# Softmax denominators in attention: a matmul with ones that gives them in the output's own layout, in place of denominators carried beside the values and two transposes

**Profile.** How to read it: one execution, slowest core, us unless ns; L and a number is a source line. 1 busy time by engine, 2 the same in 40 slices (tenths; PEclk the granted TensorE clock), 3 DMA queues, 4 the chain that set the end, 5 groups by cost and what they waited for, 6 DMA issues and landing times. The chain is left out here.

```text
span 3056.6 us, 60356 instructions
## 1 busy us (share of the span) xinstructions
PE 2838.4 (93%) x23998; PEld 2134.6 (70%) x23998; DVE 2095.7 (69%) x6103; ACT 1175.9 (38%) x2059; POOL 984.5 (32%) x1024
## 2 busy tenths in 40 slices
PE   8997999999899879897999999999999997899798
PEld 5665766566566656576888888888888885666464
DVE  5766356110376789665999899999989996667534
ACT  5654211222367679554222222222222221665532
POOL 1332000133233222000444444444444444233355
PEclk9999999999999999998999999999999997999899
DMA  4011220234401000402120000000000001100076
GB/s 142 30 43 33 58 70 21 71 95 129 124 29 43 16 12 1 148 19 93 61 72 5 5 5 5 5 6 5 5 5 5 5 5 55 48 30 29 22 240 208
DMA packets 112677, 152.91 MB, mean 50 GB/s; under 512 B 14608, under 2 KB 92688, under 8 KB 112016
## 3 DMA queue, kind: packets, MB, share of 16 engines
q1 hardware_dynamic: 100608, 126.89, 12.4%
q0 software_dynamic: 10752, 21.11, 2.7%
q10 hardware_dynamic: 1040, 1.05, 0.1%
HBM read 102.76 MB, written 46.27 MB: 49 GB/s over the span
## 5 line engine op out<-in xcount | busy, mean ns | idle before, releaser
L2226 POOL TENSOR_TENSOR pk_hisig<-pk_hihot,pk_sigs 128x512 f16<-128x512 f16 x512 | 520.2, 1043 | 664.9 <-DVE pk_hihot L2502 663.4
L2324 PE MATMUL pk_ps<-X,dw_downT 128*128 128x256 f32 x2048 | 480.6, 386 | 0.0
L2370 PE MATMUL pk_ps<-ew_up,pk_act_h 128*128 128x256 f32 x2048 | 461.4, 384 | 1.7 <-DVE pk_act_h L2490 1.7
L2370 PEld LDWEIGHTS pk_ps<-ew_up,pk_act_h 128*128 128x128 f32 x2048 | 390.6, 192 | 57.6 <-issue 2.0
L2324 PEld LDWEIGHTS pk_ps<-X,dw_downT 128*128 128x128 f32 x2048 | 381.1, 191 | 60.1 <-issue 14.8
L2234 ACT ACTIVATE pk_act_h<-pk_ps 128x512 f32<-128x512 f32 x256 | 152.8, 597 | 546.6 <-PE pk_ps L2324 546.6
L2503 DVE TENSOR_TENSOR pk_lohot<-pk_iota_h,pk_ps 128x1024 f16<-128x1024 f16 x256 | 310.2, 1212 | 0.0
L686 DVE TENSOR_REDUCE a_mx<-a_ps_s 128x8 f32<-128x1024 f32 x192 | 226.3, 1221 | 117.7 <-PE a_ps_s L517 103.5
L343 ACT ACTIVATE a_pT<-a_ps_s 128x512 f32<-128x512 f32 x384 | 197.8, 605 | 122.4 <-PE a_ps_s L534 122.3
L2490 DVE TENSOR_TENSOR pk_act_h<-pk_act_h,pk_ps 128x512 f32<-128x512 f32 x256 | 171.3, 679 | 61.3 <-PE pk_ps L2354 61.3
L444 POOL TENSOR_TENSOR X<-a_y,a_tmp 128x256 f32<-128x256 f32 x96 | 69.8, 727 | 407.8 <-ACT a_y L349 406.4
(11 more groups left out here) (419 smaller groups left out, 5175.0 us busy)
## 6 DMA issues: line engine op xcount, KB each, us to landing
ro_w<-in_L_W SPq DMA_DIRECT2D x16, 1024.0 KB, 7.3
sent<-pk_zero SPq DMA_DIRECT2D x3, 3072.0 KB, 11.0
mo_xb<-sent SPq DMA_DIRECT2D x36, 256.0 KB, 4.3
made<-mo_yb SPq DMA_DIRECT2D x36, 256.0 KB, 3.8
i_ctx_t<-in_ctxT SPq DMA_DIRECT2D x16, 512.0 KB, 3.6
i_side<-in_side SPq DMA_DIRECT2D x16, 512.0 KB, 4.7
row_dram<-sh_row SPq DMA_DIRECT2D x8, 512.0 KB, 3.0
sum_dram<-sh_new SPq DMA_DIRECT2D x8, 512.0 KB, 2.9
```

The costliest lines, as they stand in the source:

```text
L2226: ins = pool.tensor_tensor(hisig[:, buf, n, :, :, :], hi, sig2.broadcast_to([P, TP, 2, ECH]), ALU.mult)
L2324: ins = pe.matmul(hid.bank(f"h{c}")[:, j * 2 * P:(j + 1) * 2 * P], downT[:, k, e * P:(e + 1) * P], XT[:, p, k, :], start=(k == 0), stop=(k ...
L2370: ins = pe.matmul(tail.bank("y")[:, 0:D], act_h[:, p % 2, c, s * P:(s + 1) * P], up[:, c, :], start=(c == 0), stop=(c == ECH - 1))
```

**Timings so far.**

- median of 3 runs: 3057.18 us (3054.99 to 3058.42)
- the profiled execution: own time, span: 3058.42 us, 3056.6 us
- busy share of the span: TensorE, VectorE, ScalarE, GpSimd: 93%, 69%, 38%, 32%
- mean granted TensorE clock: 0.978
- attention stages, us from the start: 41 to 289, 820 to 1070, 2607 to 2860
- TensorE busy in these: 223.8 of 248, 224.0 of 250, 229.5 of 253 us
- VectorE busy in these: 176.8, 177.6, 173.8 us
- TensorE idle before line 534, all 96 tiles: 59.2 us, all for VectorE's maxima (line 686)
- VectorE on one tile (from 157.5 us): maxima, turning (line 701), reciprocal, add of maxima, multiply (line 708), turning back: 2.36, 0.70 to 0.71, 0.25, 0.69, 0.41, 0.45 us
- VectorE idle before the maxima of that tile: 1.63 us

**Computes.**

```python
def attention(x, ctx, tau, delta, Wq, bq, Wk, bk, Wv, bv, Wo, bo):   # D = 256, H = 16, DK = 16
    qh, kh, vh = heads(layernorm(x) @ Wq.T + bq), heads(ctx @ Wk.T + bk), heads(ctx @ Wv.T + bv)
    s = einsum('blhe,bshe->bhls', qh, kh) * tau + delta
    a = softmax(s / sqrt(DK), axis=-1)
    out = einsum('bhls,bshd->blhd', a, vh).reshape(B, L, D)
    return x + out @ Wo.T + bo
```

**Change tried.** The values' weights hold zeros where they held ones: 16 columns of one head's values and 16 of zeros, at the left for one head and at the right for the other, so that two matmuls add up to 32 rows with the outputs of two heads. A new tile `ones` of the same pattern gives, with sixteen more matmuls, the sums in the same layout in the other half of the same PSUM bank. VectorE inverts all 128x256 sums straight from PSUM and multiplies the outputs by them into `oT`; there is no transpose. `o_taken` is now signalled by that multiply, behind the addition of the maxima, and is also what the output rows wait for.

```diff
@@ -219,6 +219,7 @@
         bk4 = sb("bk4", [P, 2, KC])
         bvw = sb("bvw", [P, KC, P])
         bo2 = sb("bo2", [P, D])
+        ones = sb("ones", [P, 3 * DK])
         ctx_t, side = (inputs.at[n] for n in ("ctx_t", "side"))
         xn = sb("xn", [P, G, D])
         xnT = sb("xnT", [P, KC, GT])
@@ -228,9 +229,7 @@
         v = sb("v", [P, 2, G * HEADS // 2, 3 * DK])
         pT = sb("pT", [P, HEADS, P])
         mx = sb("mx", [P, 2, 5, 32])
-        turned = sb("turned", [P, 2 * D])
-        rden = sb("rden", [P, HEADS])
-        rows_o = sb("rows_o", [P, D])
+        rden = sb("rden", [P, D])
         oT = sb("oT", [P, 2, KC, P])
         y = sb("y", [P, 2, D])
         tmp = sb("tmp", [P, 2, D])
@@ -253,8 +252,7 @@
         s_full, max_ready = sem("s_full"), sem("max_ready")
         z_full, max_added = sem("z_full"), sem("max_added")
         p_full, p_taken = sem("p_full"), sem("p_taken")
-        o_full, o_taken, den_ready = sem("o_full"), sem("o_taken"), sem("den_ready")
-        turned_back = sem("turned_back")
+        o_full, den_ready, o_taken = sem("o_full"), sem("den_ready"), sem("o_taken")
         y_full, y_taken, tmp_ready, x_ready = sem("y_full"), sem("y_taken"), sem("tmp_ready"), sem("x_ready")
         row_link = sem("row_link")
         stats_link, stats_ready = sem("stats_link"), sem("stats_ready")
@@ -544,7 +542,7 @@
                     ins = pe.transpose(ps_z[:, f * P:(f + 1) * P], mx_flat[:, lo:lo + P], ident[:, :])
                 ins.then_inc(z_full, 1)
 
-            def values_over_sums(t):
+            def values_and_sums(t):
                 g, u = t // G, t % G
                 s = g % 2
                 pe.wait_ge(p_taken, 4 * t + 4)
@@ -556,14 +554,17 @@
                     for e in range(2):
                         half = e * DK
                         for r in range(4):
-                            dst = ps_o[32 * r:32 * r + 32, c * D:(c + 1) * D].rearrange("p (b e n) -> p b e n", e=2, n=32)
-                            ins = pe.matmul(dst[:, :, e, :], v[:, s, u * HEADS // 2 + 4 * c + r, half:half + 32],
-                                            pT[:, 4 * r + 2 * c + 1 - e, :].rearrange("p (b n) -> p b n", n=32),
-                                            start=True, stop=True, skip_group_check=True)
+                            pe.matmul(ps_o[32 * r:32 * r + 32, c * P:(c + 1) * P],
+                                      v[:, s, u * HEADS // 2 + 4 * c + r, half:half + 32], pT[:, 4 * r + 2 * c + 1 - e, :],
+                                      start=(c == 0 and e == 0), stop=(e == 1), skip_group_check=True)
+                        for r in range(4):
+                            ins = pe.matmul(ps_o[32 * r:32 * r + 32, D + c * P:D + (c + 1) * P],
+                                            ones[:, half:half + 32], pT[:, 4 * r + 2 * c + 1 - e, :],
+                                            start=False, stop=(e == 1), skip_group_check=True)
                 ins.then_inc(o_full, 1)
 
             def output_rows(t):
-                pe.wait_ge(turned_back, t + 1)
+                pe.wait_ge(o_taken, t + 1)
                 if t:
                     pe.wait_ge(y_taken, t)
                 for k in range(KC):
@@ -619,7 +620,7 @@
                 if t + 1 < TILES:
                     scores(t + 1)
                 if t:
-                    values_over_sums(t - 1)
+                    values_and_sums(t - 1)
                 first_filler(g, u)
                 turned_scores(t)
                 if t + 1 < TILES:
@@ -659,7 +660,7 @@
                 queries(0, c, s_banks[2 + c])
             if not late_rows:
                 offsets()
-            pe.wait_ge(zero_ready, 2)
+            pe.wait_ge(zero_ready, 4)
             pe.wait_ge(k_taken, 2)
             scores(0)
             pe.wait_ge(bo_taken, 1)
@@ -672,7 +673,7 @@
                 if t == 1:
                     columns_taken(1, 1)
                 tile(t // G, t % G)
-            values_over_sums(TILES - 1)
+            values_and_sums(TILES - 1)
             for t in (TILES - 2, TILES - 1):
                 output_rows(t)
 
@@ -694,24 +695,16 @@
                 dve.tensor_tensor(q, ps_z[:, 0:2 * P].rearrange("p (f a n) -> p f a n", f=2, a=1).broadcast_to(each), q,
                                   ALU.add).then_inc(max_added, 1)
 
-            blocks = turned[:, :].rearrange("p (b a n) -> p b a n", a=4, n=DK)
-
-            def turn_sums(t):
+            def divide(t):
                 dve.wait_ge(o_full, t + 1)
-                dve.transpose(turned[:, :], ps_o[:, :]).then_inc(o_taken, 1)
-                dve.wait_ge(o_taken, t + 1)
-                dve.reciprocal(rden[:, :].rearrange("p (b e) -> p b e", e=2), blocks[:, :, 1:3, 0]).then_inc(den_ready, 1)
+                dve.reciprocal(rden[:, :], ps_o[:, D:2 * D]).then_inc(den_ready, 1)
 
             def divided(t):
-                ratios = rows_o[:, :].rearrange("p (b e n) -> p b e n", e=2, n=DK)
-                dve.wait_ge(den_ready, 2 * t + 1)
-                dve.tensor_tensor(ratios, blocks[:, :, 0:4:3, :],
-                                  rden[:, :].rearrange("p (b e a) -> p b e a", e=2, a=1).broadcast_to([P, 8, 2, DK]),
-                                  ALU.mult).then_inc(den_ready, 1)
                 if t >= 2:
                     dve.wait_ge(y_full, t - 1)
-                dve.wait_ge(den_ready, 2 * t + 2)
-                dve.transpose(oT[:, t % 2, :, :].rearrange("p k n -> p (k n)"), rows_o[:, :]).then_inc(turned_back, 1)
+                dve.wait_ge(den_ready, t + 1)
+                dve.tensor_tensor(oT[:, t % 2, :, :], ps_o[:, 0:D].rearrange("p (k n) -> p k n", k=KC),
+                                  rden[:, :].rearrange("p (k n) -> p k n", k=KC), ALU.mult).then_inc(o_taken, 1)
 
             def row_stats(t):
                 link = Tally(row_link, t, 2)
@@ -724,7 +717,7 @@
                 if t + 1 < TILES:
                     maxima(t + 1)
                 if t:
-                    turn_sums(t - 1)
+                    divide(t - 1)
                 if t + 1 < TILES:
                     add_maxima(t + 1)
                 if t:
@@ -774,7 +767,10 @@
 
             if not arrival:
                 scales_of(0)
-            dve.memset(v[:, :, :, DK:2 * DK], 1.0).then_inc(zero_ready, 1)
+            dve.memset(v[:, :, :, DK:2 * DK], 0.0).then_inc(zero_ready, 1)
+            ones_v = ones[:, :].rearrange("p (a b) -> p a b", a=3)
+            dve.memset(ones_v[:, 1, :], 0.0).then_inc(zero_ready, 1)
+            dve.memset(ones_v[:, 0:3:2, :], 1.0).then_inc(zero_ready, 1)
             dve.memset(mx_flat, 0.0).then_inc(zero_ready, 1)
             if arrival and arrival.x_first:
                 first_rows()
@@ -797,12 +793,12 @@
             dve.tensor_tensor(bo2[:, :], ps_y[:, 0:D], bo[:, :], ALU.add).then_inc(bo_taken, 1)
             if arrival:
                 scales_of(1)
-            dve.wait_ge(zero_ready, 2)
+            dve.wait_ge(zero_ready, 4)
             maxima(0)
             add_maxima(0)
             for t in range(TILES):
                 tile(t // G, t % G)
-            turn_sums(TILES - 1)
+            divide(TILES - 1)
             divided(TILES - 1)
             for t in range(TILES - 3, TILES):
                 row_stats(t)
```

**Estimate beforehand.** The prediction took TensorE as busy almost throughout the three attention stages, with gaps only before the turned scores. Added matmuls left 56 us and stage ends 1 us: 3057 + 57 = 3114 us, range 3096 to 3127.

**Effect.** Run time went up by 1.1%.

| | before | after |
|---|---|---|
| median | 3057.41 us (4 runs) | 3089.68 us (4 runs, 3086.13 to 3091.94) |
| ratio, 95% interval | | 1.0106, 1.0088 to 1.0124 |
| span of the profiled execution | 3056.6 us | 3086.4 us |
| TensorE, VectorE, ScalarE busy | 2838.4, 2095.7, 1175.9 us | 2916.1, 2094.2, 1176.6 us |
| TensorE idle before the turned scores | 59.2 us | 11.4 us |

A forecast was written before the change was run, and what follows sets the result against it.

The forecast's parts named there:

- the loss would depend on the filler: Attention tiles, values to turned scores: added matmuls partly absorbed by TensorE's gap; 18.6 us for an attention stays.
- full tiles: 13 tiles of an attention with 512-column projections as filler: no TensorE gap before line 534, all 1.08 us stays.
- tiles with a gap that ends with VectorE's maxima: Per attention: 12 tiles with transposes, gap 0.88 us, 0.2 us left; five late tiles, gap 1.47 us, nothing stays.
- the price of the added matmuls, 1.08 us: TensorE, each attention tile: sixteen ones-matmuls cost what the present sixteen values-matmuls take, 104 us over 96 tiles before absorption.
- an overlap of new and old matmuls: TensorE, attention tiles: part of the new matmuls might overlap the old ones, so the time could come out lower; no size.
- 0.2 us left over in 36 tiles: Tiles with transposes as filler, 12 an attention: 1.08 us added against a gap of 0.88 us leaves 0.2 us each.
- the same sum: Three attentions: 13 x 1.08 + 12 x 0.2 + 2 x 1.08 = 18.6 us for each, 56 us for three.
- a cost, 0.3 us at the end of each attention: VectorE's work for a tile grows by about 0.4 us, costing some 0.3 us at each stage's end, 1 us in all.
- The size of the reciprocal: VectorE's new 128x256 reciprocal: 1.74 us, estimated at 6.2 ns a column from those of 16 and 32 columns.
- a shorter chain only as a way for the whole loss to vanish: Rival: the shorter chain back to the output pays, added work disappears in waits, about 3055 us; same 0.04, faster 0.03.

**Why the direction was right and the size wrong.**

**The main cause of the loss is TensorE's time for the sixteen added matmuls of a tile.** With those matmuls left out and all else of the change kept, the kernel took 3052.0 us, against 3089.7 us with them and 3057.4 us before. They cost 0.87 us where TensorE has no gap, which is 15 times an attention (13 tiles whose filler is a projection, and the last two groups of values): 3 x 15 x 0.87 = 39 us, and 37.7 us were measured. With the old work of VectorE kept and the sixteen values-matmuls made twice instead, the kernel took 3094.3 us against 3058.2 us, 36 us more.

**That the loss would depend on the filler was right.** The forecast took the time from values to turned scores apart by filler: full tiles, where projections leave TensorE no gap, pay all; tiles with a gap that ends with VectorE's maxima pay only what the gap does not take up. The distances from one turned-scores group to the next grew by 0.87 us in full tiles and by nothing in those with a gap of 0.88 or 1.47 us. With 32 matmuls added to the kernel before, the gaps ran full and those tiles grew too, by 0.80 and 0.21 us; that kernel took 3165.1 us, 107 us above before.

**The step that failed is the price of the added matmuls, 1.08 us.** It was the busy time of the present sixteen (32 records), taken as if another sixteen would cost it again. One, two and three such groups in a row are busy for 1.08, 1.96 and 2.83 us, so 0.87 us is the price of a further one and 0.21 us is a part that the run of matmuls has once, however long it is. The timeline of before held part of the hint: values started at 157.39 us and the next group at 158.41 us, 1.02 us later and not 1.08. The busy time of a group of TensorE runs over into the next group. The Trainium skill says in Perfetto Trace Analysis, section Tensor Engine Instruction (MATMUL, LD_WEIGHTS), that the end of a TensorE instruction in a profile is a model and not a measurement; the overlap of these rows agrees with it. The prediction named an overlap of new and old matmuls as a way to come out lower, but gave it no size. At 0.21 us too much in 45 places, and with 0.2 us left over in 36 tiles that in fact paid nothing, the term was 3 x (15 x 0.21 + 12 x 0.2) = 17 us too large: with 0.87 us the same sum would have come to 39 us and not 56. That is the larger part of the 24 us by which the forecast was too high.

**A second, smaller step missed: the gain from VectorE's change was put at nothing.** The forecast counted only a cost, 0.3 us at the end of each attention, and that is there: with the sums' matmuls left out the last row of an attention is done 0.27 us later behind the last turned scores than before (9.26 us for 8.99 us). The size of the reciprocal was estimated well (1.74 us; it took 1.75 us), and it is hidden, as VectorE waited for the transposed maxima at that point. But the shorter chain also pays, in a place where the forecast did not look; it had a shorter chain only as a way for the whole loss to vanish. In the first tiles of the first two attentions VectorE also takes the statistics of arriving rows. There the old chain (a multiply that waited for GpSimd, 2.17 us, and a second transpose) held up the maxima, with gaps of up to 1.89 us on TensorE (timeline of before: VectorE, GpSimd, TensorE):

```profile
46.36 2.17 DVE L708 TENSOR_TENSOR a_rows_o<-a_turned,a_rden 128x256 f32<-128x256 f32 x1
48.57 0.45 DVE L714 STREAM_TRANSPOSE a_oT<-a_rows_o 128x256 f32<-128x256 f32 x1
48.94 0.71 DVE L752 BATCH_NORM_STATS2 a_first_bst<-X 128x6 f32<-128x256 f32 x2
49.68 0.25 DVE L757 BATCH_NORM_AGGREGATE MV<-a_first_bst 128x2 f32<-128x6 f32 x2
49.97 2.36 DVE L686 TENSOR_REDUCE a_mx<-a_ps_s 128x8 f32<-128x1024 f32 x2
```
```profile
45.90 2.36 POOL L433 TENSOR_TENSOR a_kT<-a_kraw,i_side 128x1024 f32<-128x1024 f32 x1 [20.45 <-ACT a_kraw L304]
```
```profile
52.38 1.61 PE L534 MATMUL a_ps_s<-a_qT,a_kT 32*128 32x128 f32 x32 [1.88 <-DVE a_mx L686]
```

The maxima start at once behind the statistics: VectorE sets the pace here. In the kernel after they start with 1.31 us of idle time before them (timeline of after, VectorE):

```profile
49.04 2.36 DVE L687 TENSOR_REDUCE a_mx<-a_ps_s 128x8 f32<-128x1024 f32 x2 [1.31 <-issue]
```

Two distances between turned scores became shorter by 0.94 and 0.68 us in the first attention and by 0.95 and 0.69 us in the second, with or without the added matmuls, 3.3 us in all. When the multiply of the changed kernel was made to read a copy in SBUF, so that it had both operands there again (3088.5 us), they became shorter by only 0.45 and 0.52 us in the first attention: VectorE's wait for GpSimd is one part of this gain, and the shorter list of instructions the other.

**What stays open.** A third distance, in the first attention, was 9.39 us before and 7.77 us after. In the profile of before the granted clock fell to 0.50 there, which is 1.2 GHz (stretch of the trace of before: bounds and length in us, busy us of each engine, PEclk, DMA; then a projection in that stretch and the same one a tile later, timeline of TensorE):

```profile
54.00:56.00 2.00, 2.00 (x6) 1.73 (x7) 1.32 (x3) 1.96 (x4) 0.00 (x0) 0.50 0.00 0
```
```profile
54.40 2.87 PE L498 MATMUL a_ps_m<-a_wv,i_ctx_t 128*128 128x256 f32 x8
...
63.15 1.89 PE L498 MATMUL a_ps_m<-a_wv,i_ctx_t 128*128 128x256 f32 x8
```

The slower matmuls are the whole 1.6 us: from the turned scores at 52.38 us to the output rows at 57.10 us it is 4.72 us, and for the same groups a tile later (61.77 to 64.88 us) 3.11 us. Why the clock fell is not shown. TensorE had just stood idle for 1.88 us, but behind a wait of 1.89 us in the second attention the same distance stayed at 7.77 us, and of the six profiles only that of before has the dip here. The dip is seen once and can't be put down to the change. The sum of price, relief, the cost at the ends and this dip is 3 x 15 x 0.87 - 3.3 + 3 x 0.28 - 1.6 = 35 us, and the two spans differ by 29.8 us. Within the attentions the distances grew by 31.9 us in all, where 3 x 14 x 0.87 - 3.3 - 1.6 = 31.6 us were to be expected. The missing 5 us lie outside them, where the trace shows no cause, and are within the 6 us by which four runs of the kernel after differ.

**What to carry to other kernels.**

Price added matmuls by the distance from start to start in a run of them, or by the difference of two runs of different length, never by the busy time of a whole short group. Then lay the price beside the gap of each kind of tile, one by one: an added 0.87 us costs nothing in front of a gap of 0.88 us and all of it where the filler is long. Where an engine off the path gets shorter work, look for the few stretches (first tiles, here) where it does set the pace.

**What the runs showed of the hardware.**

- The reciprocal of VectorE goes by the column: 0.253 us for 16, 0.352 us for 32, 1.748 us for 256 fp32 columns, 6.2 ns for each further column over the whole range (the first two read SBUF, the last PSUM).
- VectorE's fp32 multiply of 128x256 with both operands in SBUF takes 0.41 us, or 2.15 us when it meets GpSimd's 2.36 us tensor_tensor, and it ends some 0.3 us behind it (21 of 96 before, all that met it, and 21 of 96 again with the copy). With one operand in PSUM all 96 took 0.41 to 0.43 us, though 21 of them met it; one ran from 182.40 us, inside GpSimd's from 181.91 to 184.28 us. The Trainium skill states this in SBUF — State Buffer, section SBUF: two separate sides: a VectorE operation with two SBUF inputs and a GpSimd operation that reads SBUF exclude each other on a shared pair of ports for the whole instruction. The traces agree.
- A run of sixteen fp32 matmuls with 32 weight columns each, in rounds of four column groups, is busy for 1.08 us, and each further sixteen add 0.87 us (32 busy for 1.96 us, 48 for 2.83 us), at a granted clock of 1.00.
